# Layer 0 attention: first maximum scores behind the scores of the batch in front, VectorE in a new order

## The diff under test

`max_scores(b + 2, 0)` moves from the middle of a batch to behind `scores(b + 1)`, at the end of batch b's pass, with `scores` moved ahead of the loop for batch 0. `minus_max(b, 2)` takes the place in the middle. The last two maxima of a batch are one instruction that reads two neighbouring banks, so the banks are numbered anew. VectorE's pass begins with the first maximum and the statistics of x, ahead of the normalisation; the statistics of the residual come ahead of the spreading of q, and the copy of v behind the double maximum.

```diff
--- before.py
+++ after.py
@@ -135,8 +135,8 @@
     oT_ready = sem("l0_oT_ready")
     x1_stats = sem("l0_x1_stats")
 
-    xp, yp = psum[:, 0, :], psum[:, 6, :]
-    maxp = [psum[:, i, :] for i in (1, 5)]
+    xp, yp = psum[:, 5, :], psum[:, 6, :]
+    maxp, max_pair = [psum[:, i, :] for i in (0, 1)], psum[:, 0:2, :]
     tp = [psum[:, i, :] for i in (2, 3, 4, 7)]
     xnp, nump = (xp[:, 0:S], maxp[0][:, 0:S]), (xp[:, S:S + E], maxp[1][:, 0:E])
     placep = xp[:, S + 64:S + 64 + 8 * E]
@@ -361,7 +361,7 @@
                              start=False, stop=True, skip_group_check=True).then_inc(rsem["place_done"], 1)
 
         def max_scores(b, u):
-            if u == 0:
+            if u == 0 and b < 2:
                 pe.wait_ge(qz_ready, b + 1)
                 pe.wait_ge(kT_ready, b + 1)
             wait(pe, mx_ready, 4 * b + 2 * u)
@@ -421,9 +421,10 @@
             projections(b, b)
         max_scores(0, 0)
         max_scores(0, 1)
+        scores(0)
+        max_scores(1, 0)
         for b in range(B):
             s, more = b % 2, b + 2 < B
-            scores(b)
             minus_max(b, 0)
             if b >= 4:
                 route_transpose(b - 4)
@@ -436,13 +437,11 @@
             minus_max(b, 1)
             if b >= 4:
                 affinity(b - 4)
-            if b + 1 < B:
-                max_scores(b + 1, 0)
+            minus_max(b, 2)
             if b >= 1:
                 o_transpose(b - 1, 1 - s)
             if more:
                 x_transpose(b + 2, s)
-            minus_max(b, 2)
             minus_max(b, 3)
             if b >= 1:
                 output(b - 1, 1 - s)
@@ -453,6 +452,10 @@
             else:
                 route_transpose(B - 4)
             values(b)
+            if b + 1 < B:
+                scores(b + 1)
+            if more:
+                max_scores(b + 2, 0)
         affinity(B - 4)
         back_transposes(B - 1, 1)
         route_transpose(B - 3)
@@ -664,6 +667,10 @@
             dve.wait_ge(max_done, 4 * b + k + 1)
             if k == 0:
                 wait(dve, t_done, 4 * (b - 1))
+            if k == 3:
+                nc.vector.tensor_reduce(mx[:, s, 2 * Q4:4 * Q4], max_pair.rearrange("p a (h t) -> p a h t", h=Q4),
+                                        AX_X, ALU.max).then_inc(mx_ready, 2)
+                return
             nc.vector.tensor_reduce(mx[:, s, Q4 * k:Q4 * k + Q4], maxp[k % 2].rearrange("p (h t) -> p h t", h=Q4),
                                     AX_X, ALU.max).then_inc(mx_ready, 1)
 
@@ -700,14 +707,18 @@
             v_copy(b, b)
         for b in range(2, 4):
             x_stats(b, b % 2)
-        for k in range(4):
+        for k in (0, 1, 3):
             maxima(0, 0, k)
         for b in range(B):
             s, more = b % 2, b + 2 < B
+            if b + 1 < B:
+                maxima(b + 1, 1 - s, 0)
             if b in close_at:
                 locate_rows(close_at[b])
                 if close_at[b] >= SPREAD:
                     locate_position(close_at[b])
+            if b + 4 < B:
+                x_stats(b + 4, s)
             if b == 0:
                 dve.wait_ge(rsem["wsum_done"], 1)
                 nc.vector.tensor_copy(rt["wsum"][:], yp[:, 0:E]).then_inc(rsem["wsum"], 1)
@@ -715,10 +726,7 @@
                 normalise(b - 1, 1 - s)
             if b >= 4:
                 num_copy(b - 4)
-            if b + 4 < B:
-                x_stats(b + 4, s)
             if b + 1 < B:
-                maxima(b + 1, 1 - s, 0)
                 maxima(b + 1, 1 - s, 1)
             if b >= 1:
                 residual(b - 1, 1 - s)
@@ -728,20 +736,20 @@
                 choose_spread(q, b - GROUPS[q][1] - 2)
             if b in close_at and close_at[b] < SPREAD:
                 locate_position(close_at[b])
+            if 1 <= b < B - 1:
+                residual_stats(b - 1, 1 - s)
+                if b - 2 >= SCALED:
+                    route_scale(b - 2)
             if more:
                 q_spread(b + 2, s)
+            if b + 1 < B:
+                maxima(b + 1, 1 - s, 3)
+            if more:
                 v_copy(b + 2, s)
-            if b + 1 < B:
-                maxima(b + 1, 1 - s, 2)
-                maxima(b + 1, 1 - s, 3)
             if b == B - 1:
                 residual_stats(b - 1, 1 - s)
                 route_scale(b - 2)
                 choose(NG - 2)
-            elif b >= 1:
-                residual_stats(b - 1, 1 - s)
-                if b - 2 >= SCALED:
-                    route_scale(b - 2)
         num_copy(B - 4)
         normalise(B - 1, 1)
         route_scale(B - 2)
```

## What the kernel has to compute

```python
H, Hd = (NHEAD, HEAD_DIM)                        # 16 heads of 8
qh = (q @ Wq.T + bq).reshape(B, S, H, Hd).transpose(0, 2, 1, 3)
kh = (k @ Wk.T + bk).reshape(B, S, H, Hd).transpose(0, 2, 1, 3)
vh = (v @ Wv.T + bv).reshape(B, S, H, Hd).transpose(0, 2, 1, 3)
scores = jnp.einsum('bhqd,bhkd->bhqk', qh, kh) / jnp.sqrt(jnp.float32(Hd))
attn = jax.nn.softmax(scores, axis=-1)
out = jnp.einsum('bhqk,bhkd->bhqd', attn, vh)
...
x = x + _L0_xattn_ref(_layernorm(x, axis=-1), ctx_1024, ctx_1024, ...)
x = x + _L0_ffn_ref(_layernorm(x, axis=-1), ...)      # routed experts
x = x + _L1_xattn_ref(_layernorm(x, axis=-1), ctx_1024, mask_BxS2_bf1, ...)
x = x + _L1_ffn_ref(_layernorm(x, axis=-1), ...)
```

## The kernel as it stood

| | |
|---|---|
| time, median of 3 runs | 877.76 us (877.58 to 877.91) |
| the profiled execution | 884.83 us, span 883.1 us, mean granted clock 0.971 |
| TensorE matmuls busy | 810.2 us (92%) |
| weight loads busy | 670.0 us (76%) |
| VectorE busy | 681.1 us (77%) |
| ScalarE busy | 443.0 us (50%) |
| GpSimd busy | 480.6 us (54%) |
| chain that ended last | TensorE 81%, VectorE 6%, issue 6%, ScalarE 2% |
| L667, the maxima of layer 0 | 128 instructions, 81.5 us, 678 ns each |

### One profiled run, no edit

One profiled execution on the slowest core, in us unless ns is written; L12 is line 12 of the kernel. 1 busy time (PEld: TensorE's weight loads), 2 busy tenths in 40 slices (PEclk: granted clock), 3 DMA queues, 4 the chain that ended last, 5 costly groups with the idle time before them and its releaser, 6 DMA issues.

```text
span 883.1 us, 30379 instructions
## 1 busy us (share of the span) xinstructions
PE 810.2 (92%) x11077; PEld 670.0 (76%) x11107; DVE 681.1 (77%) x1921; ACT 443.0 (50%) x1075; POOL 480.6 (54%) x973
## 2 busy tenths in 40 slices
PE   4999999988499997899999999999999999999964
PEld 2777777765488886688888888888888888888842
DVE  3788988886624556478898888988889888888875
ACT  1566665555055564344545545455554545545532
POOL 7567678786512224244646556465665646555341
PEclk9999999999889998799999999999999999999995
DMA  9666330000555652021211212121121211212120
GB/s 243 226 255 260 138 103 14 14 20 26 161 139 155 161 158 67 11 59 36 62 39 50 53 36 66 38 62 42 36 68 36 65 39 44 60 36 59 30 59 9
DMA packets 57988, 71.47 MB, mean 81 GB/s; under 512 B 8050, under 2 KB 34546, under 8 KB 57842
## 3 DMA queue, kind: packets, MB, share of 16 engines
q1 hardware_dynamic: 42546, 45.08, 19.4%
q10 hardware_dynamic: 13248, 20.26, 6.3%
q0 software_dynamic: 2048, 4.20, 1.6%
HBM read 45.13 MB, written 24.38 MB: 79 GB/s over the span
## 4 chain that ended last, share of the span: by engine, by line
PE 81%; DVE 6%; issue 6%; ACT 2%; SPq 1%; POOL 1%; DMA 1%; ACTq 0%; another core or an unknown queue 0%; DVEq 0%; POOLq 0%
PE psum L1713 7%; PE psum L1639 6%; PE psum L1746 6%; PE psum L1669 6%; PE psum L1630 6%; PE psum L1689 6%; PE psum L975 4%; PE psum L965 4%; PE psum L399 3%; PE psum L380 3%; PE psum L387 3%; PE psum L1757 3%; PE psum L1732 2%; PE psum L371 2%; PE psum L1703 2%
## 5 line engine op out<-in xcount | busy, mean ns | idle before, releaser
L1911 ACT ACTIVATE a_pT<-psum 128x512 f32<-128x512 f32 x128 | 69.5, 594 | 48.3 <-PE psum L1713 25.5
L2064 DVE TENSOR_REDUCE a_mxf<-psum 128x4 f32<-128x512 f32 x128 | 81.8, 680 | 3.7 <-PE psum L1703 2.9
L667 DVE TENSOR_REDUCE l_mx<-psum 128x4 bf16<-128x512 f32 x128 | 81.5, 678 | 2.6 <-PE psum L371 1.3
L1470 POOL TENSOR_TENSOR f_hd<-f_hmc,f_wmean 128x1 f32<-128x1 f32 x32 | 6.8, 212 | 136.2 <-DVE f_hr L2178 136.2
L502 ACT ACTIVATE l_pT<-psum 128x512 f32<-128x512 f32 x128 | 71.3, 598 | 13.5 <-PE psum L387 12.9
L1630 PEld LDWEIGHTS psum<-a_xT,a_Wq 128*128 128x128 f32 x512 | 66.2, 196 | 15.3 <-issue 14.4
L1639 PEld LDWEIGHTS psum<-a_cTm,a_Wk 128*128 128x128 f32 x512 | 65.1, 199 | 13.2 <-issue 11.9
L1639 PE MATMUL psum<-a_cTm,a_Wk 128*128 128x128 f32 x512 | 71.2, 283 | 1.9 <-POOL a_cTm L1426 1.1
L1713 PE MATMUL psum<-a_qT,a_kT 64*128 64x128 f32 x1024 | 72.2, 281 | 0.0
L1630 PE MATMUL psum<-a_xT,a_Wq 128*128 128x128 f32 x512 | 71.1, 283 | 0.5 <-ACT a_xT L1894 0.5
L1689 PE MATMUL psum<-a_Wv,a_cTm 128*128 128x512 f32 x128 | 70.1, 630 | 1.7 <-DVE a_kT L2052 0.8
(11 more groups left out here) (305 smaller groups left out, 2220.2 us busy)
## 6 DMA issues: line engine op xcount, KB each, us to landing
sorted_x<-r_zeros ACTq DMA_DIRECT2D x12, 1408.0 KB, 6.1
a_r_all<-a_r_rows SPq DMA_DIRECT2D x64, 256.0 KB
e_w<-in_E_W1b SPq DMA_DIRECT2D x39, 258.0 KB, 2.8
e_xt<-sorted_x SPq DMA_DIRECT2D x39, 64.0 KB, 2.4
sorted_y<-e_yt ACTq DMA_DIRECT2D x39, 64.0 KB, 2.4
a_cin<-in_ctx SPq DMA_DIRECT2D x32, 64.0 KB
out<-f_x SPq DMA_DIRECT2D x32, 64.0 KB
x_res<-in_x SPq DMA_DIRECT2D x1, 512.0 KB, 7.2
```

Source lines behind the costliest of these rows:

```text
L667: nc.vector.tensor_reduce(mx[:, s, Q4 * k:Q4 * k + Q4], maxp[k % 2].rearrange("p (h t) -> p h t", h=Q4), AX_X, ALU.max).then_inc(mx_ready, 1)
L1911: nc.scalar.activation(pT[:, 2 * half + e, :], tp[e], ACT.Exp, scale=SCALE).then_inc(exp_ready, 1)
L2064: nc.vector.tensor_reduce(mxf[:, hh:hh + 4], maxp[e].rearrange("p (h t) -> p h t", h=Q4), AX_X, ALU.max).then_inc(mxf_ready, 1)
```

## Measured

The kernel now needs 1.8% more time.

The changed kernel is slower: a median of 891.9 us (886.87 to 893.7, four runs) against 877.67 us, ratio 1.0179 (95% interval 1.0140 to 1.0218; the two medians by themselves give 1.0162). Run again in turn with the kernel before it took 889.55 us against 875.79, ratio 1.0156 (1.0128 to 1.0184): 14 us more.

What follows compares the result with a forecast made beforehand. TensorE back to back and an equally long engine chain were taken to bound a 5.97 us batch; joining makes 6.31, plus 0.1 or so. Losing 0.34 to 0.5 us in about 25 batches, 8.5 to 12 us, gives 887 us, range 876 to 892.

Steps and rivals of the forecast that it cites:

- The chain between the engines is as long as TensorE's own work, and the matmuls were hidden in the middle of it: Steady batch: TensorE runs back to back, the chain is as long; first maximum scores, 0.34 us, run while VectorE normalises.
- Joined, their 0.34 us lie on the chain: Behind the scores, ahead of the back transposes: the matmuls lengthen the chain to 2.06 + 0.34 + 0.64 + 3.27 = 6.31 us.
- The joined matmuls must wait for the double maximum, some 0.1 us more: Second loop, through both overwritten banks: double maximum done after 4.5 us, scores after 4.34, so another 0.1 us or so lost.
- VectorE does a maximum and statistics ahead of the normalisation: VectorE's pass start: named as a reason that the time taken from the middle gives nothing back; no time of its own.
- 0.34 to 0.5 us in about 25 batches, 8.5 to 12 us, 887 us: Whole layer: loss per batch times batches; first batches and those with routing places said to differ, nothing behind the layer recovering it.
- the one of 5.97 that it calls steady and sums: Batch of the kernel before whose scores start 5.97 us apart (151.54 to 157.51), taken as the steady batch.
- Its 23 waits of 10.3 us ahead of the normalisation: VectorE's waits for TensorE's back transposes over the layer: 23 times, 10.3 us; 0.29 us in the steady batch.
- The rival: Joined matmuls beside the scores' tail in other row groups: some 0.1 us a batch won, about 875 us; over 0.2% faster 0.17.

## Review

### Why the prediction was half right: the mechanism held, the count of batches and one link did not

The main cause of the loss is the joining, which is the move of the first maximum scores to straight behind the scores of the batch in front. They now stand on TensorE between the scores and the back transposes, which VectorE's normalisation waits for. There they lie on a loop that goes once round per batch: normalisation, transpose of its result, output and projections, scores, and back to the normalisation. With that TensorE order alone, VectorE untouched, the kernel took 896.79 us against 875.79 (1.0239); with the joining undone and the copy of v where it had been it took 877.74 against 875.66 (1.0020), though the double maximum and the moved statistics stayed. A clean batch, as most are, went from 5.88 to 6.34 us. From the first weight load of the scores to that of the next, before (70.60 to 76.48 us in the second trace of the kernel before) and after (81.69 to 88.03):

| link | before | after | difference |
|---|---|---|---|
| scores to the next load on TensorE | 1.07 | 1.15 | +0.08 |
| the joined matmuls | none | 0.34 | +0.34 |
| subtraction of the maxima to the normalisation | 1.00 | 1.13 | +0.13 |
| normalisation to the transpose of its result | 0.63 | 0.60 | -0.03 |
| that transpose to the next scores | 3.18 | 3.12 | -0.06 |
| sum | 5.88 | 6.34 | +0.46 |

*The chain between the engines is as long as TensorE's own work, and the matmuls were hidden in the middle of it.* Right. Leaving them out of the kernel before altogether changed nothing (874.37 us against 875.79, ratio 0.9982, interval 0.9955 to 1.0009), and TensorE idled 0.28 us in their place.

*Joined, their 0.34 us lie on the chain.* Right: 82.84 to 83.18 us in the changed kernel's trace, 0.34.

*The joined matmuls must wait for the double maximum, some 0.1 us more.* Right in size: 0.08. They load 0.05 us after it ends. The two lengths behind it were both shorter than forecast (from the transpose's load, 4.22 us to the end of the double maximum, not 4.5, and 4.19 to the end of the scores, not 4.34), so it is in part luck that the difference held. With VectorE's old order, where the late maxima end later, TensorE stood still 0.28 us there, and the batch took 6.50 us.

*VectorE does a maximum and statistics ahead of the normalisation.* This was named and put at nothing, which failed. By the timeline it costs 0.13 us: VectorE had been idle there for 0.28 us, but now starts its maximum only after the joined matmuls and is busy with the statistics until 84.3 us, when the normalisation starts. With TensorE's new order and VectorE's old one, the same link took 0.99 us, not 1.13.

*0.34 to 0.5 us in about 25 batches, 8.5 to 12 us, 887 us.* This step failed, above all by its count. (The upper end is 12.5 us, not 12.) The size held for a clean batch (0.46), but all 31 intervals between scores lengthened, and the prediction put in nothing for the first batches and those with routing places. Nineteen intervals grew by the clean 0.46 us, 8.7 us together. Nine grew by more, 5.9 us together: 0.64, 0.63 and 0.51 in the early batches, 0.66 twice behind batches where VectorE's choice of experts met an addition on GpSimd, 0.82 twice where routing places are computed, 0.60 behind the first of these, and 0.52 near the end. The first and the last two grew by 0.15 to 0.36, 0.8 us together. That is 15.4 us between the starts of the first and the last scores. To the last weight load of the scores layer 0 grew by 15.2 us (189.9 to 205.1), the time by 13.8 to 14.2 us. The 887 us stand for 9.2 us, or 0.37 in 25 batches. With 0.46 these would be 11.5, so of the 6 us missing to 15.2 some 2.3 are the size and 3.7 the count.

How the prediction came to 25 it does not say. It had one trace, in which nine late batches took 5.95 to 6.9 us in the kernel before, among them the one of 5.97 that it calls steady and sums. A second trace of the same kernel has 5.88 us in all nine. Its 23 waits of 10.3 us ahead of the normalisation are not those of the layer either, which had 25 and 11.7 us in that trace; no term rests on them.

*The rival: the joined matmuls run beside the tail of the scores and cost nearly nothing, and VectorE's filled waits bring 0.1 us a batch.* Neither half came. In the changed kernel the double maximum ended at 82.79 us, when the scores were all but through (81.69 + 1.14 = 82.83), so the joined matmuls had no tail to run beside. The Trainium skill's page "TensorEngine Tiling (Array Packing)", section Key Properties, says that different tiles of the array can load weights and multiply in parallel; no run here shows it for these matmuls. And the filled wait ahead of the normalisation (10.3 us, or 8.2 in the second trace, to 2.1) came back as waits for the output matmul (2.5 to 19.4 us) and for the joined matmuls (8.2 us).

One thing that the prediction did not see: the copy of v behind the double maximum is a cost of its own once the joining is gone. The routing transpose overwrites the bank that v is read from; without the joining it waited for that copy, the batch took 6.04 us and the kernel 884.07 us (1.0096), and with the copy back ahead 5.88 us and 877.74 us. In the changed kernel the wait does not show, since the joined matmuls take up that time. So the two costs do not add: TensorE's order alone +21 us, VectorE's other moves without the joining +8, both +14.

### What to carry to other kernels

Before moving work to another place in an engine's order, find the loop that goes once round per iteration and sum its links from the timeline: work that fills a wait on that loop can be free, and the same work ahead of the wait was paid in full here, 0.34 us in each clean batch. A wait of another engine that a new order fills is worth nothing if that engine is not the last link; here it came back at the next things that VectorE waited for. Take a second trace before reading a kernel's irregular stretches as its own, and count every iteration that the loop goes through.

### What the runs showed of the hardware

A VectorE operation on two tensors in SBUF took more than twice its time when GpSimd had begun an addition of two tensors 0.02 us earlier. In the changed kernel:

```profile
99.24 0.46 POOL L200 TENSOR_TENSOR l_xb<-x_res,l_bo 128x128 f32<-128x128 f32 x1
99.26 0.52 DVE L604 TENSOR_TENSOR r_score<-r_tmp,r_weight 128x64 f32<-128x64 f32 x1
```

In the kernel before the same operation ran beside GpSimd's normalisation of x, which reads one tensor:

```profile
95.36 0.87 POOL L194 TENSOR_SCALAR l_xn<-x_res,l_mv,l_rs 128x128 f32<-128x128 f32 x1
95.42 0.22 DVE L601 TENSOR_TENSOR r_score<-r_tmp,r_weight 128x64 f32<-128x64 f32 x1
```

There VectorE kept its 0.22 us, and GpSimd took 0.87 where it mostly takes 0.81. One tensor on GpSimd's side is no safeguard, though: with TensorE's new order alone, two operations of VectorE of that size took 0.36 us beside the same normalisation, which had begun some 0.15 us ahead of them. The new order shifted the two engines against each other so that VectorE's choice of experts met the addition in two batches running (0.52 us here, 0.53 for another operation in the next, which took 0.28 in a later batch). Each time the double maximum ended some 0.2 us later against the scores, and the next scores came 6.54 us behind, where later batches with the same choice of experts and no such meeting have 6.34. The Trainium skill's page "GPSIMD Engine Reference", section Specifications, says that GpSimd's interfaces to SBUF are shared with VectorE, with contention for VectorE instructions of two SBUF inputs; the traces agree, with 0.52 against 0.22 us beside the addition.

The double maximum over two banks took 1.21 us, where two single ones took 1.28 in the kernel before: the instruction saved is worth 0.07 us.
